# A graph network on one core: layer 1's destination scores copied by ScalarE, and a pair's two weightings in one VectorE instruction

**Profiler page.** How to read it: one execution, slowest core, us unless ns; L and a number is a source line. 1 busy time by engine, 2 the same in 40 slices (tenths; PEclk the granted TensorE clock), 3 DMA queues, 4 the chain that set the end, 5 groups by cost and what they waited for, 6 DMA issues and landing times. The chain is left out here.

```text
span 3176.6 us, 58698 instructions
## 1 busy us (share of the span) xinstructions
PE 2619.6 (82%) x18015; PEld 2279.1 (72%) x18015; DVE 2458.8 (77%) x6899; ACT 1633.0 (51%) x3553; POOL 1610.1 (51%) x1491
## 2 busy tenths in 40 slices
PE   6888855678200059999999899999999999999999
PEld 2666644643100059999999789999999999999998
DVE  8877769979734546666666588889888898889887
ACT  1766636744334434444444355555555555555554
POOL 3777747357788743333332044444444444444443
PEclk7999978999655579999999999999999999999999
DMA  4877748979257822222222133333323332332332
GB/s 99 248 237 243 243 121 272 334 108 99 59 118 166 168 59 81 81 81 81 81 81 74 68 92 92 95 97 89 97 90 96 93 93 90 95 96 90 96 89 69
DMA packets 313534, 377.98 MB, mean 119 GB/s; under 512 B 104217, under 2 KB 244322, under 8 KB 311846
## 3 DMA queue, kind: packets, MB, share of 16 engines
q1 hardware_dynamic: 233190, 263.67, 26.9%
q0 software_dynamic: 80224, 112.94, 16.7%
HBM read 302.17 MB, written 207.16 MB: 160 GB/s over the span
## 5 line engine op out<-in xcount | busy, mean ns | idle before, releaser
L1839 POOL DMA_INDIRECT u_gb<-GS,u_idx x391 | 392.8, 1005 | 767.6 <-ACT u_gb L1929 614.2
L1976 PE MATMUL u_U_ps<-low,u_hT_hi 128*128 128x512 f32 x1564 | 430.2, 396 | 0.0
L1997 PE MATMUL u_O_ps<-low,u_uT_hi 128*128 128x256 f32 x3128 | 419.8, 277 | 0.0
L1562 POOL DMA_INDIRECT m_xin<-Xfull,m_idx x196 | 202.7, 1034 | 413.1 <-ACT m_xn L1683 352.2
L1949 ACT ACTIVATE u_xn<-u_xt,u_nmr,u_rstd 128x256 f32<-128x256 f32 x391 | 214.6, 596 | 336.2 <-DVE u_nmr L1879 336.2
L1997 PEld LDWEIGHTS u_O_ps<-low,u_uT_hi 128*128 128x128 f32 x3128 | 386.6, 188 | 0.0
L1976 PEld LDWEIGHTS u_U_ps<-low,u_hT_hi 128*128 128x128 f32 x1564 | 293.6, 188 | 72.8
L1897 DVE SCALAR_TENSOR_TENSOR u_uT_lo<-u_uT_ps,u_uT_hi 128x512 fp32r<-128x512 f32 x391 | 252.0, 686 | 81.4 <-ACT u_uT_hi L1955 75.5
L1955 ACT ACTIVATE u_uT_hi<-u_uT_ps 128x512 fp32r<-128x512 f32 x391 | 212.7, 596 | 143.0 <-PE u_uT_ps L1987 141.4
L1929 ACT ACTIVATE u_gb<-ub1r 128x512 f32<-128x512 f32 x391 | 226.5, 627 | 95.0 <-DVE u_ua L1909 84.5
L1976 PE MATMUL u_U_ps<-low,u_hT_lo 128*128 128x512 f32 x782 | 263.5, 418 | 4.2 <-DVE u_hT_lo L1891 4.2
(11 more groups left out here) (366 smaller groups left out, 6902.7 us busy)
## 6 DMA issues: line engine op xcount, KB each, us to landing
u_xt<-Xfull SPq DMA_DIRECT2D x195, 256.0 KB, 2.6
out_dram<-u_ot SPq DMA_DIRECT2D x195, 256.0 KB, 2.8
Xfull<-in_x SPq DMA_DIRECT2D x78, 510.0 KB
R<-b_acc SPq DMA_DIRECT2D x98, 256.0 KB, 2.3
GS<-m_gs SPq DMA_DIRECT2D x49, 512.0 KB, 4.3
F<-b_high SPq DMA_DIRECT2D x49, 260.0 KB, 5.1
b_fring<-by_dst SPq DMA_DIRECT2D x49, 256.0 KB
H<-b_h SPq DMA_DIRECT2D x49, 256.0 KB
```

Of the source, the lines that this page charges most:

```text
L1562: pool.indirect_dma_start(out=xin[:, s, j, q, :], out_offset=None, in_=Xfull, in_offset=bass.IndirectOffsetOnAxis(ap=idx[:, s, j, q:q + 1] ...
L1839: pool.indirect_dma_start(out=gb[:, s, j, :], out_offset=None, in_=GS, in_offset=bass.IndirectOffsetOnAxis(ap=idx[:, s, j:j + 1], axis=0), ...
L1976: mm = pe.matmul(U_ps[j][:, :], hT[h_part][:, k, j * P:(j + 1) * P], uw1[w_part][:, k, :], start=((w_part, h_part) == PARTS[0] and k == 0) ...
L1997: mm = pe.matmul(O_ps[:, j * D:(j + 1) * D], uT[u_part][:, j, m, :], uw2[w_part][:, m, :], start=((w_part, u_part) == PARTS[0] and m == 0) ...
```

**Starting point.**

| what | us |
|---|---|
| median of three runs | 3181.24 |
| the profiled execution's own time | 3178.37 |
| its span in the trace | 3176.6 |
| VectorE busy over the span | 2458.8 (77%) |
| ScalarE busy | 1633.0 (51%) |
| TensorE busy | 2619.6 (82%) |
| one weighting, 128x256, median of 98 in layer 1 | 0.424 |
| one score copy on VectorE, 128x8, median of 49 (mean 0.204 between 500 and 630 us) | 0.165 |
| one copy of a product from PSUM on ScalarE, 128x264, median of 98 | 0.392 |
| the one copy of 128x4 from PSUM on ScalarE behind the loop | 0.17 |
| GpSimd's gathers of `found` beside the loop end at | 592 |

**Task.**

```python
def gat_conv(h, src, dst, W, al, ar, residual):
    feat = (h @ W).reshape(N, H, D)
    el = jnp.sum(feat * al, axis=-1)
    er = jnp.sum(feat * ar, axis=-1)
    e = jax.nn.leaky_relu(el[src] + er[dst], NEG_SLOPE)
    emax = jax.ops.segment_max(e, dst, num_segments=N)
    ex = jnp.exp(e - emax[dst])
    denom = jax.ops.segment_sum(ex, dst, num_segments=N)
    a = ex / denom[dst]
    msg = feat[src] * a[:, :, None]
    rst = jax.ops.segment_sum(msg, dst, num_segments=N)
    if residual:
        rst = rst + h.reshape(N, H, D)
    return jax.nn.elu(rst).reshape(N, H * D)
```

**Modification.** The copy of the destination scores from `f2` to `er4`, on VectorE once a pair, goes; ScalarE writes them from PSUM into `er4`, with one more instruction a tile, ahead of the copy of the 260 other columns. The two weightings of a pair in layer 1 become one instruction over both tiles. The loop on VectorE is three rounds shorter, and the table is waited for behind it.

```diff
                     def weigh(G_, source, gate, made, tiles=2):
                         gate()
+                        if tiles == 2:
+                            dve.tensor_tensor(val[:, G_ % 2, :, :].rearrange("p j (h d) -> p j h d", h=HEADS),
+                                              fring[:, G_ % FR, :, :].rearrange("p j (h d) -> p j h d", h=HEADS),
+                                              a4[:, :, 2 * G_:2 * G_ + 2].rearrange("p h j -> p j h").unsqueeze(3).to_broadcast(
+                                                  [P, 2, HEADS, D_HEAD]), ALU.mult).then_inc(made, 1)
+                            return
                         for j in range(tiles):
...
-                    def copy_er(G_):
-                        dve.wait_ge(f2_made, G_ + 1)
-                        dve.tensor_copy(er4[:, :, 2 * G_:2 * G_ + 2], f2[:, G_ % FR, :, FROW:FWIDE].rearrange("p j h -> p h j")).then_inc(er_copied, 1)
-
...
-                    for T in range(PAIRS + 9):
+                    for T in range(PAIRS + 6):
...
-                        if 9 <= T:
-                            copy_er(T - 9)
                         dve.drain()
...
+                    dve.wait_ge(f2_made, PAIRS)
                     dve.wait_ge(f2fix_made, 1)
...
                             act.wait_ge(g_out[(t // 2) % FR], 16 * (t // 2 // FR))
-                            act.wait_ge(er_copied, t // 2 - FR + 1)
-                        last = act.activation(f2[:, (t // 2) % FR, t % 2, :], F_ps[t % 2][:, 0:FWIDE], ACT.Copy)
-                        last.then_inc(f2_made if t % 2 else f2_even, 1)
+                        act.activation(er4[:, :, t], F_ps[t % 2][:, FROW:FWIDE], ACT.Copy)
+                        act.activation(f2[:, (t // 2) % FR, t % 2, 0:FROW], F_ps[t % 2][:, 0:FROW], ACT.Copy).then_inc(f2_made if t % 2 else f2_even, 1)
```

More of the change, by code:

```diff
@@ L739, in build @@
                  "sum_turned", "sum_scanned", "sum_back", "found_in", "weights_done"))
-            (val_made, acc_made, ex_made, h1_made, turned, f_summed, f2_made, er_copied) = (sm(n) for n in (
-                "val_made", "acc_made", "ex_made", "h1_made", "turned", "f_summed", "f2_made", "er_copied"))
+            (val_made, acc_made, ex_made, h1_made, turned, f_summed, f2_made) = (sm(n) for n in (
+                "val_made", "acc_made", "ex_made", "h1_made", "turned", "f_summed", "f2_made"))
             (c_made, rfix_made, efix_made, hfix_made, fix_turned, fixT_made, fix_summed, f2fix_made, er_fixed, fix_out,
```

**Estimate beforehand.** VectorE's spacing of starts was taken to bound layer 1's loop: rounds of 3.11 becoming 2.96 us save 6 to 7 us over some 40 rounds and the start, or 1 to 2 if DMA limits; forecast 3176 us, 8 in 10 between 3170 and 3182.

**Outcome.** New time over old: 0.9982, so close to no change.

The kernel takes 3176.54 us after the change (median of 21 runs, 3173.44 to 3178.51) against 3181.93 before (21 runs beside them): 5.4 us less, a ratio of 0.9982 with a 95% interval of 0.9976 to 0.9988. The forecast was 3176 within 3170 to 3182.

What follows compares the result with a forecast made beforehand.

Steps and rivals of the forecast that it cites:

- VectorE sets the pace, and spacings of starts count, not durations: Layer 1's loop, steady part: VectorE busy 28.2 of 30 us; distances between starts make a round 2.96 instead of 3.11 us.
- While the gathers run the copy is slower in part: Layer 1's loop until 592 us: score copy averages 0.20 against 0.16, adding a little; 6 to 7 us in all.
- The DMA engines at 341 GB/s may be all there is: Layer 1's loop: the shorter round asks for about 356 GB/s; if 341 is all, only about 1 to 2 us won.
- ScalarE's narrow copies lengthen the cycle with TensorE: Tail of layer 1's loop: one narrow copy makes the 2.82 us cycle some 2.9 to 3.0, just under VectorE's new round.
- The strongest way to a slower kernel: TensorE and ScalarE's cycle: each narrow copy adds 0.2 us or more, round 3.22, about 5 us lost, 3186; slower's chance 0.07.

**Why the prediction was right, and which of its steps were not.**

The main cause of the 5.4 us is that the score copy left VectorE, which sets the pace of layer 1's loop. With this move alone, the two weightings left apart, the loop lost 5.0 of the 5.6 us that it lost in all and the kernel took 0.9986 of the time before (0.9977 to 0.9995). The merged weighting alone left the time where it was (0.9998, 0.9989 to 1.0007), though the loop in its trace was 1.7 us shorter, half of the 3.4 that its shorter rounds promised; the other half was lost beside GpSimd's gathers, where rounds took 3.17 us instead of 3.04.

The whole can be laid out between the first and the last weighting, from the profiled executions; each row is one step on from the row above, with what had been changed by then:

| step | us from first to last weighting | difference |
|---|---|---|
| the kernel before | 147.16 | |
| GpSimd's gathers held back behind the loop | 144.88 | -2.28 |
| gathers back beside it, the copy moved to ScalarE | 142.15 | -2.73 |
| weighting merged as well, loads issued a pair earlier | 138.83 | -3.32 |
| loads at their old place: the change as made | 141.67 | +2.84 |

So on top of the moved copy the merged weighting brought 3.3 us with earlier loads, and 0.5 as the change was made. Single rounds that are 0.35 us longer with no wait to explain it come once or twice in some of these loops, so the differences are good to some tenths.

- *VectorE sets the pace, and spacings of starts count, not durations.* Right. The prediction made a round of 3.11 into one of 2.96 by 0.08 for the weighting and 0.07 to 0.08 for the copy, and rounds without a wait measure 2.96; by durations, the two parts (2 x 0.424 for the weightings and 0.165 for the copy, against one of 0.692) would have promised 0.32.
- *While the gathers run the copy is slower in part, "which adds a little"; 6 to 7 us in all.* The step that was mis-sized. The gathers added 2.3 us to the loop, by the run that held them back; without any wait for loads the change is worth 8.3 (147.16 to 138.83), not 6 to 7. The mean of the copy that the forecast went by (0.204 against 0.162 after the gathers' end) understates it, since 13 of its 39 copies came after the gathers had ended, at 590.6 us rather than the 592 that the forecast took. The 26 beside them took 0.225 on the mean, which is 1.7 us in all, and seven weightings there took 0.49 instead of 0.42, another 0.5; the rounds were mostly 3.11, 3.17 and 3.31 in turn. That gathers lengthen the copy fits the Trainium skill, "SBUF — State Buffer", section "Who interferes with whom", by which a VectorE copy can enter a mode that uses the port pair shared with GpSimd; the trace agrees, with copies of 0.28 us on the mean beside gathers, where only the weighting was merged, and 0.16 where the gathers were held back. The run that held them back took away their transfers along with GpSimd's work, so by which way they lengthen the copy no run here shows.
- *The DMA engines at 341 GB/s may be all there is; then 1 to 2 us are won.* Wrong in its mechanism. The shorter round did meet the loads, and it cost 2.8 us (nine waits, 3.7 us in all, less the 0.09 that VectorE idles before any weighting), but not for want of bandwidth: with each load issued a pair earlier the same engines moved 352 GB/s and no wait was left. The loads were late: one is issued two rounds ahead, behind a store that waits for VectorE. That was 5.9 us ahead of the weighting before the change and is 5.6 with undisturbed rounds of 2.96, and one load took 6.3. A share of 1.00 in the windows view was no ceiling, either; it read 1.07 after.
- *ScalarE's narrow copies lengthen the cycle with TensorE to 2.9 to 3.0, just under VectorE's round.* Right: 2.89. *The strongest way to a slower kernel, 0.2 us or more for each narrow copy,* did not come: one delays ScalarE's next start by 0.05 to 0.06 us, and with all of them doubled the rounds were still 2.96.

So the forecast of 3176 came out at 3176.5 with two errors of opposite sign in it: about 2 us too little for taking the copy away from the gathers, and 2.8 us lost to late loads where the forecast, a gain of 5 us, stood only 1 to 2 under its own sum of 6 to 7. That it came within 1 us is luck; that VectorE's spacings set the round is not.

The loop lengths are single executions each. The waits for loads differ from one to the next (3.7 us in the profiled run after the change, 1.7 us in the one with doubled copies), and the kernel with earlier loads was not timed beside the change itself, only each beside the kernel before (0.9976, 0.9967 to 0.9985, and 0.9982, 0.9976 to 0.9988). The kernel with doubled copies, whose loads stand where the change left them, came out at 0.9978. That the earlier loads take the waits away is shown in the trace; that they make the kernel faster than the change alone the times do not settle.

**What to carry to other kernels.**

Cost an instruction on a pacing engine by the distance between starts, and then ask what else it touches: a small copy that took up 0.08 us of a round cost almost as much again while another engine's gathers ran beside it (2.3 us over some 27 rounds). When a round gets shorter, look at every transfer that is issued a fixed number of rounds ahead: its lead shrinks with the round (from 5.9 to 5.6 us here) while its landing time need not, and a saturated-looking DMA share does not tell late from limited (it read 1.00 at 341 GB/s, 1.07 at 347 and 1.03 at 352). Issuing each load a pair earlier told the two apart with one line.

**What the hardware showed that was not expected.**

A VectorE copy of 8 elements a partition went from 0.16 to 0.30 us beside GpSimd's indirect gathers; each copy of 0.29 us or more ended within 0.02 us of a gather's end. The gathers are longer beside VectorE's loop as well, up to 1.48 us instead of 0.95, but that need not be the copy's doing: with the copy gone they still took up to 1.49. With the weighting merged alone, the loop ran in step with the gathers, at 3.17 us a round, which swallowed half of what the merge was to save.

On ScalarE a copy of four columns from PSUM lasts 0.17 to 0.20 us and yet moves the next start by only about 0.05.
